# Routed experts: rows sorted by expert through DRAM, and tiles of one expert each

### What is the reference?

```python
def _L1_ffn_ref(x, gate_w, expert_w):          # x 16x64x512, gate_w 512x8, expert_w 8x512x512
    E = gate_w.shape[-1]
    logits = jnp.einsum('bsh,he->bse', x, gate_w)
    topv, topi = jax.lax.top_k(logits, 2)
    w = jax.nn.softmax(topv, axis=-1)
    onehot = jax.nn.one_hot(topi, E, dtype=x.dtype)
    w_e = jnp.einsum('bske,bsk->bse', onehot, w)
    return jnp.einsum('bsh,eho,bse->bso', x, expert_w, w_e)
...
x = x + _L0_xattn_ref(_layernorm(x), ctx, ...)
x = x + _L0_ffn_ref(_layernorm(x), ...)
x = x + _L1_xattn_ref(_layernorm(x), ctx, ctx, ...)
x = x + _L1_ffn_ref(_layernorm(x), gate_w, expert_w)
```

### What was edited?

Each row is entered once for each of its two experts in a list sorted by expert, and TensorE works through the list in tiles of 128 rows that belong to one expert; 23 tiles are enough for any routing. The normed rows are kept in row form (`norm.rows`, eight tiles). From the counts of rows by expert (matmuls with a triangle and with ones) VectorE gives every entry a slot. GpSimd scatters the normed rows into a DRAM tensor `slots`, in which each expert has room for 1,024 rows and which is filled with zeros during the window attention. VectorE also makes a plan: for each of the 23 tiles its expert and the row in `slots` where it begins. ScalarE fetches the rows of a tile, TensorE transposes them, ScalarE and VectorE split them, and TensorE multiplies them with the one expert. VectorE copies the product out, it is stored to a DRAM tensor `outs`, and when all are stored GpSimd gathers two rows for each row of `X`, which VectorE weights and adds. Expert weights lie in a ring of four (`W`), which holds weights of the gated part and of the cross attention earlier; experts 4 to 7 are split by GpSimd alone. The core of the diff; the lines removed are those of the routed part above.

```diff
+CAP = BATCH * SEQ
+SLOT_TILES = 2 * CAP // P + EXPERTS - 1
+RING = 4
...
+    def row(self, t, slot):
+        return self.rows[t if len(self.rows) == TT else slot]
...
+                sp.wait_ge(S["zeroed"], 2)
+                sp.wait_ge(S["const_loaded"], 16)
+                for e in range(EXPERTS):
+                    sp.dma_start(d["slots"][e * CAP:(e + 1) * CAP, :].rearrange("(a p) e -> p a e", p=P),
+                                 blank[:].unsqueeze(1).broadcast_to([P, CAP // P, E])).then_inc(S["const_loaded"], 16)
                 ffn.first_loads(sp)
+                sp.wait_ge(S["const_loaded"], 16 + 16 * EXPERTS)
...
-        self.wq = [sb(f"ca_wq{part}", [P, 2, EC, QC], F32R) for part in ("h", "l")]
+        self.wq = [sh.W[:, 0:2, part] for part in range(2)]
+        self.wo = [sh.W[:, 2:4, part] for part in range(2)]
...
+    EARLY, LATE = range(TT - 2), range(TT - 2, TT)
+    CHUNKS = EXPERTS * EC
+    XR, YR, RAW = 3, 3, 4
...
+                for k in range(EC, CHUNKS):
+                    if k >= EC + RAW:
+                        sp.wait_ge(S["w_split"], k - RAW + 1)
+                    e, p = k // EC, k % EC
+                    sp.dma_start(raw[:, k % RAW, :], d["experts"][e, p * P:(p + 1) * P, :]).then_inc(raw_loaded[k % RAW], 16)
...
+                def logits(tiles):
+                    for t in tiles:
                         tok = slice(t * P, (t + 1) * P)
                         for c in range(EC):
-                            last = mm3(nc, D[:, t % 4, :], sh.NTh[:, c, tok], sh.NTl[:, c, tok],
-                                       w[0][:, par, c, :], w[1][:, par, c, :], c == 0, c == EC - 1)
-                        last.then_inc(S["d_mm"], 1)
-                pipeline(pe, step, *STEPS)
+                            last = mm3(nc, LG[tiles is LATE][:, t, :], sh.NTh[:, c, tok], sh.NTl[:, c, tok],
+                                       gw[0][:, c, :], gw[1][:, c, :], c == 0, c == EC - 1)
+                        last.then_inc(S["lg_mm"], 1)
...
+                def turn(j):
+                    pe.wait_ge(row_loaded[j % XR], 16 * (j // XR + 1))
+                    if j >= 2:
+                        pe.wait_ge(S["x_lo"], j - 1)
+                    for c in range(EC):
+                        last = nc.tensor.transpose(T[j % 2][:, c * P:(c + 1) * P], xr[:, j % XR, c * P:(c + 1) * P], ident)
+                    last.then_inc(S["x_tr"], 1)
+                pe.wait_ge(S["planned"], 1)
+                turn(0)
+                for j in range(SLOT_TILES):
+                    if j + 1 < SLOT_TILES:
+                        turn(j + 1)
+                    at_ring = pe.value_load(plan[0:1, 0, j:j + 1], min_val=0, max_val=RING - 1)
+                    need = pe.value_load(plan[0:1, 1, j:j + 1], min_val=EC, max_val=CHUNKS)
+                    pe.wait_ge(S["x_lo"], j + 1)
+                    if j >= 4:
+                        pe.wait_ge(S["y_copied"], j - 3)
+                    pe.wait_ge(S["w_split"], need)
+                    place_of = slice(j % TT * P, (j % TT + 1) * P)
+                    for c in range(EC):
+                        hi, lo = (W[:, bass.ds(at_ring, 1), part, c, :].rearrange("p a n -> p (a n)") for part in range(2))
+                        last = mm3(nc, D[:, j % 4, :], sh.NTh[:, c, place_of], sh.NTl[:, c, place_of], hi, lo,
+                                   c == 0, c == EC - 1)
+                    last.then_inc(S["d_mm"], 1)
...
+                def expert_high(e):
+                    for p in range(EC):
+                        k = e * EC + p
+                        act.wait_ge(raw_loaded[k % RAW], raw_turn(k))
+                        nc.scalar.activation(W[:, place(e), 0, p, :], raw[:, k % RAW, :], ACT.Copy).then_inc(S["w_hi"], 1)
+                def fetch(j):
+                    act.wait_ge(S["planned"], 1)
+                    if j >= XR:
+                        act.wait_ge(S["x_tr"], j - XR + 1)
+                    start = act.value_load(plan[0:1, 2, j:j + 1], min_val=0, max_val=EXPERTS * CAP - P)
+                    act.dma_start(xr[:, j % XR, :], d["slots"][bass.ds(start, P), :]).then_inc(row_loaded[j % XR], 16)
+                def keep(j):
+                    act.wait_ge(S["y_copied"], j + 1)
+                    act.dma_start(d["outs"][j * P:(j + 1) * P, :], yr[:, j % YR, :]).then_inc(kept[j % YR], 16)
+                for t in LATE:
                     norm.root(act, t, t % 2)
-                for t in REST:
-                    norm.high(act, t, NT_BANKS[t % 2])
-                for half in range(2):
-                    act.wait_ge(S["lgT_mm"], half + 1)
-                    nc.scalar.activation(lgT[:, half * TT * P // 2:(half + 1) * TT * P // 2], LGT[:, half, :],
-                                         ACT.Copy).then_inc(S["lgT_copied"], 1)
-                act.wait_ge(S["chain"], 1)
-                nc.scalar.activation(e2[:], e2[:], ACT.Exp).then_inc(S["exped"], 1)
-                def step(n, u, e):
-                    p, par = u % TT, (u // TT + 1) % 2
-                    if live(n + AHEAD, UNITS) and p < EC:
-                        act.wait_ge(raw_loaded[p % 2], 32 * e + 16 * (p // 2 + 1))
-                        if p == 0 and (not isinstance(n, int) or n >= TT):
-                            act.wait_ge(S["d_mm"], TT * e)
-                        nc.scalar.activation(w[0][:, par, p, :], raw[:, p % 2, :], ACT.Copy).then_inc(S["w_hi"], 1)
-                pipeline(act, step, *STEPS)
+                for t in LATE:
+                    norm.high(act, t, T[t % 2])
+                for e in (1, 2, 3):
+                    expert_high(e)
+                act.wait_ge(S["weighed"], 1)
+                nc.scalar.activation(e2[:], e2[:], ACT.Exp).then_inc(S["weighed"], 1)
+                act.wait_ge(S["scattered"], 32 * TT)
+                for j in range(XR):
+                    fetch(j)
+                for j in range(SLOT_TILES):
+                    act.wait_ge(S["x_tr"], j + 1)
+                    if j >= TT:
+                        act.wait_ge(S["d_mm"], j - TT + 2)
+                    nc.scalar.activation(sh.NTh[:, :, j % TT * P:(j % TT + 1) * P], T[j % 2].rearrange("p (c n) -> p c n", c=EC),
+                                         ACT.Copy).then_inc(S["x_hi"], 1)
+                    if j + XR < SLOT_TILES:
+                        fetch(j + XR)
+                    if j >= 2:
+                        keep(j - 2)
+                keep(SLOT_TILES - 2)
+                keep(SLOT_TILES - 1)
...
+                def expert_low(e):
+                    for p in range(EC):
+                        k = e * EC + p
+                        gp.wait_ge(S["w_hi"], k - EC + 1)
+                        nc.gpsimd.tensor_tensor(W[:, place(e), 1, p, :], raw[:, k % RAW, :], W[:, place(e), 0, p, :].bitcast(F32),
                                                 ALU.subtract).then_inc(S["w_split"], 1)
-                pipeline(gp, step, *STEPS)
+                def scatter(tiles):
+                    gp.wait_ge(S["slot_ready"], 1 if tiles is EARLY else 2)
+                    for t in tiles:
+                        for k in range(2):
+                            gp.indirect_dma_start(d["slots"], bass.IndirectOffsetOnAxis(ap=slot[:, t, k:k + 1], axis=0),
+                                                  norm.rows[t], None).then_inc(S["scattered"], 16)
+                nc.gpsimd.memset(spare[:, 0:1], 0.0).then_inc(S["w_split"], EC)
+                nc.gpsimd.memset(spare[:, 1:2], 0.0).then_inc(S["d_mm"], 1)
+                expert_low(1)
+                scatter(EARLY)
+                expert_low(2)
+                scatter(LATE)
+                expert_low(3)
+                for e in range(RING, EXPERTS):
+                    gp.wait_ge(S["planned"], 1)
+                    done = gp.value_load(free_at[0:1, e - RING:e - RING + 1], min_val=1, max_val=SLOT_TILES + 1)
+                    gp.wait_ge(S["d_mm"], done)
+                    gp.sem_inc(S["planned"])
+                    for p in range(EC):
+                        k = e * EC + p
+                        gp.wait_ge(raw_loaded[k % RAW], raw_turn(k))
+                        nc.gpsimd.tensor_copy(W[:, place(e), 0, p, :], raw[:, k % RAW, :]).then_inc(S["w_hi"], 1)
+                    expert_low(e)
+                for j in range(SLOT_TILES - YR, SLOT_TILES):
+                    gp.wait_ge(kept[j % YR], 16 * (j // YR + 1))
+                gp.wait_ge(S["slot_ready"], 3)
+                for t in range(TT):
+                    for k in range(2):
+                        n = 2 * t + k
+                        if n >= RAW:
+                            gp.wait_ge(S["combined"], n - RAW + 1)
+                        gp.indirect_dma_start(raw[:, n % RAW, :], None, d["outs"],
+                                              bass.IndirectOffsetOnAxis(ap=out_slot[:, t, k:k + 1], axis=0)).then_inc(fetched[n % RAW], 16)
...
+                norm.pair_by_vector(vec, LATE)
```

(128 more changed lines are left out.)

189 lines of the change are left out of this document (106 added, 83 removed).

### What does the profiler show before the change?

How to read it: one execution, slowest core, us unless ns; L and a number is a source line. 1 busy time by engine, 2 the same in 40 slices (tenths; PEclk the granted TensorE clock), 3 DMA queues, 4 the chain that set the end, 5 groups by cost and what they waited for, 6 DMA issues and landing times. The chain is left out here.

```text
span 1225.3 us, 23905 instructions
## 1 busy us (share of the span) xinstructions
PE 1136.3 (93%) x9182; PEld 916.8 (75%) x9182; DVE 728.4 (59%) x1526; ACT 343.0 (28%) x800; POOL 487.3 (40%) x518
## 2 busy tenths in 40 slices
PE   6686776999999889999999999999999998999998
PEld 3343444788888688888888888888888875788887
DVE  5799999454444675665655656656566566522222
ACT  3545542322222332222222222222222224110100
POOL 0665564152213345445454454544544420221310
PEclk9768665899999989999999999999999998999999
DMA  6000000321111021101011010110111000121111
GB/s 203 2 3 1 0 3 2 79 86 52 46 31 37 18 79 34 45 27 53 26 33 48 26 52 27 44 35 27 50 28 27 10 1 18 39 65 35 51 34 68
DMA packets 40988, 47.36 MB, mean 39 GB/s; under 512 B 8968, under 2 KB 22408, under 8 KB 40904
## 3 DMA queue, kind: packets, MB, share of 16 engines
q1 hardware_dynamic: 40488, 45.09, 12.5%
q0 software_dynamic: 416, 1.05, 0.3%
HBM read 44.03 MB, written 2.10 MB: 38 GB/s over the span
## 5 line engine op out<-in xcount | busy, mean ns | idle before, releaser
L102 PE MATMUL PS<-NTl,ca_wqh 128*128 128x256 f32 x512 | 144.4, 282 | 0.0
L101 PE MATMUL PS<-NTh,ca_wqh 128*128 128x256 f32 x512 | 144.3, 282 | 0.0
L103 PE MATMUL PS<-NTh,ca_wql 128*128 128x256 f32 x512 | 144.3, 282 | 0.0
L1339 DVE TENSOR_REDUCE ca_su<-room 128x4 f32<-128x256 f32 x64 | 26.8, 419 | 155.3 <-ACT room L1267 155.3
L1619 DVE SCALAR_TENSOR_TENSOR X<-PS,rf_we,X 128x512 f32<-128x512 f32 x64 | 47.8, 750 | 118.9 <-PE PS L103 118.9
L1368 DVE TENSOR_TENSOR room<-PS,ca_sinT 64x512 f32<-64x512 f32 (+1 forms) x192 | 115.1, 599 | 2.6
L101 PE MATMUL PS<-ca_woh,ca_aTh 128*128 128x512 f32 x256 | 108.2, 423 | 3.2 <-DVE X L1356 3.1
L103 PE MATMUL PS<-ca_woh,ca_aTl 128*128 128x512 f32 x256 | 103.3, 404 | 0.0
L102 PE MATMUL PS<-ca_wol,ca_aTh 128*128 128x512 f32 x256 | 102.5, 400 | 0.0
L103 PE MATMUL PS<-ca_wqh,NTl 128*128 128x512 f32 x256 | 100.9, 394 | 0.0
L102 PE MATMUL PS<-ca_wql,NTh 128*128 128x512 f32 x256 | 100.3, 392 | 0.0
(11 more groups left out here) (180 smaller groups left out, 2775.0 us busy)
## 6 DMA issues: line engine op xcount, KB each, us to landing
ca_raw<-in_L_Wq SPq DMA_DIRECT2D x32, 256.0 KB, 2.7
ca_raw<-in_L_Wo SPq DMA_DIRECT2D x32, 256.0 KB, 2.6
ca_raw<-in_experts SPq DMA_DIRECT2D x32, 256.0 KB, 2.6
room<-in_L_Wg SPq DMA_DIRECT2D x10, 256.0 KB, 2.7
room<-in_L_Wu SPq DMA_DIRECT2D x10, 256.0 KB, 3.0
room<-in_L_Wd SPq DMA_DIRECT2D x10, 256.0 KB, 3.7
ca_kvraw<-in_L_Wk SPq DMA_DIRECT2D x8, 256.0 KB, 3.4
ca_kvraw<-in_L_Wv SPq DMA_DIRECT2D x8, 256.0 KB, 3.7
```

Of the source, the lines that this page charges most:

```text
L101: nc.tensor.matmul(out, l_hi, r_hi, start=first, stop=False)
L102: nc.tensor.matmul(out, l_hi, r_lo, start=False, stop=False)
L103: return nc.tensor.matmul(out, l_lo, r_hi, start=False, stop=last)
L1339: nc.vector.reduce_sum(su[:, w, :], sm[:, w, :, :], AX_X).then_inc(S["summed"], 1)
```

### What were the times without the change?

| What | Value |
|---|---|
| Median of three runs | 1229.55 us (1228.13 to 1231.02) |
| Span of the profiled execution | 1225.3 us |
| PE (TensorE matmuls) busy | 1136.3 us (93%) |
| DVE (VectorE) busy | 728.4 us (59%) |
| ACT (ScalarE) busy | 343.0 us (28%) |
| POOL (GpSimd) busy | 487.3 us (40%) |
| DMA | 47.36 MB, mean 39 GB/s |

### What did the forecast say?

The prediction took TensorE to set the pace of the routed stage. 93 us gained in the tiles, less 35 ahead and 25 behind, is 33 us: from 1229.6 to about 1197 us, range 1172 to 1228 in 8 cases of 10.

### Faster or slower?

The kernel now needs 1.7% less time.

| | Before | After |
|---|---|---|
| Median of four runs each | 1229.76 us (1228.13 to 1231.02) | 1208.48 us (1207.54 to 1208.99) |
| Ratio, with its 95% interval | | 0.9831 (0.9817 to 0.9845) |
| Span of the profiled execution | 1225.3 us | 1206.8 us (its own time 1208.61) |

The kernel is 1.7% faster, 21.3 us by the medians and 18.5 us by the two profiled spans. First the page of after: the engines' busy times, the granted clock and the DMA share in slices of 30.2 us, and the fetches of the tiles' rows (count, KB each, median us to landing).

A forecast was written before the change was run, and what follows sets the result against it.

The forecast's parts named there:

- TensorE sets the pace, 64 units of 2.75 us become 23 tiles of 3.6 us, a gain of 93 us: Routed stage: about 176 us of expert matmul units become 83 us, each tile adding four shorter transposes and two register loads.
- The first expert matmul comes about 46 us after the last attention add: Ahead of the tiles: choice, slots, scatters, landing and fetch put the first expert matmul near 1081 us, 35 us later.
- GpSimd's fixed order sets the head: Ahead of the tiles: expert 1's split, twelve scatters, expert 2's split, four scatters, one after another until about 1072 us.
- The tail is some 28 us, 25 lost: Behind the tiles: copy and store 3.5 us, sixteen gathers 21, last addition and store 3.5, where 3 us stood.
- The zero fill costs nothing: Under the window attention: filling 16.8 MB with zeros is free because the DMA engines are nearly idle there.
- The strongest way to slower: the lower clock through all tiles: TensorE idles some 30 us, then stays at the lower clock: 23 tiles of about 6.5 us, about 1264 us; slower 0.13.

### Why was the prediction right in direction and range, and where it missed?

The forecast was 1197 us in a range of 1172 to 1228; measured were 1208.48 us, a gain of 21.3 us where 33 were forecast. In what follows the head runs from the last attention add to the first expert matmul, the tiles to the last product ready, and the tail from there to the end. **The main cause of the outcome:** 23 tiles in place of 64 units took 100.2 us off TensorE's path, and 77.4 us of it were given back at the two ends, where no expert matmul runs (head 57.4 us in place of 10.6, tail 33.8 in place of 3.2). Some 42 us of that are thirty-two indirect transfers that GpSimd issues one after another (sixteen scatters at 1.26 us, sixteen gathers in 21.9 us); the rest is the logits, the choice and the slots, expert 2's split in the middle of the scatters (4.9 us), and landings. With half of the transfers left out the kernel took 1190.31 us, 18.2 us less (its head kept some 2.7 us because the first fetch came to wait for the plan on VectorE); with the same number and half of the bytes in each, only 5.9 us less (1202.63).

Point by point:

- *TensorE sets the pace, 64 units of 2.75 us become 23 tiles of 3.6 us, a gain of 93 us.* The mechanism held. A tile takes 3.20 us, the twelve matmuls and 0.44 us of transposes; no time of the register loads shows between them. The gain was 100.2 us, 7 more than forecast.
- *The first expert matmul comes about 46 us after the last attention add.* The order of the work was right: logits, choice, slots, twelve scatters, expert 2, four scatters, landing, fetch. The size was not: 57.4 us, the largest miss. This term of the sum, 35 us lost, measured 46.8. Three things make up the 11.3 us between 46.1 and 57.4. The early slots were ready 21.8 us after the add and not 14.1, since the logits, matmuls of only eight columns, took 12.5 us, 4.5 of them because the granted clock fell to its lower level (1.2 GHz) during them, and choice, ranks and slots took 8 us from the copy of the logits on, where the forecast had the choice done by then and left 3.4 us; that is 7.7 us. The scatters were priced at their busy time of 0.95 us without the 0.30 us of pause after each; that is 4.8 us, and 2.1 us are left of it when the wait for expert 1's split, which the forecast had counted, is taken off. From the last scatter to the first matmul it was 10.5 us and not 9, 1.5 us; the forecast's own items for this (two landings of 2.7 us, transpose and split 2) make 7.4 and not 9.
- *GpSimd's fixed order sets the head.* Shown: with the four late scatters moved ahead of expert 2's split the head was 5.1 us shorter, for 4.9 us of work moved, and the kernel took 1202.59 us, 5.9 less.
- *The tail is some 28 us, 25 lost.* It was 33.8, 30.6 lost. The last product's copy and store took 3.6 us to the first gather, and the sixteen issues spread over 21.9 us, both as forecast (3.5 and 21). From the last issue to the end it was 8.3 us and not 3.5: the last gather's own landing had been left out (4.2 us from its issue to the last additions). With half of the bytes the tail was 29.0 us: 4.8 us are what full rows add on the way. Eight buffers in place of four did not measurably help (1206.91 us).
- *The zero fill costs nothing.* Not borne out: the forecast had nothing ahead of the last attention add, which stood 4.3 us later than before the change. About 2 us of this are the fill's place. From the second to the fifth addition of the window attention it took 15.7 us before, 17.5 to 18.1 us in all six kernels with the fill from 7.5 us on, and 15.7 us with the fill put off to 93.9 us and the gated part's first loads ahead of it. That kernel took 1206.54 us, which the times alone do not tell from 1208.48. The other 2.4 us lie ahead of the first addition, where the granted clock from 10 to 20 us was 0.75 and then 0.57 in place of 1.00; what made it fall is open.
- *The strongest way to slower: the lower clock through all tiles.* Half of it came true. The clock was at its lower level from the logits on, and TensorE restarted with matmuls 0.43 us apart. It rose within the first tile, and the price there was about 2.3 us (5.0 us for its twelve matmuls, against 2.75).

The granted clock of the full change shows that last point. Each row is a stretch of 15 us with the busy time and count of TensorE's matmuls, its weight loads, VectorE, ScalarE and GpSimd, then the clock as a share of 2.4 GHz, the DMA share and GB/s:

```profile
1030.00:1045.00 15.00, 12.74 (x68) 10.17 (x67) 8.03 (x23) 2.48 (x8) 0.13 (x2) 0.84 0.24 75
1045.00:1060.00 15.00, 14.29 (x68) 13.89 (x67) 5.29 (x28) 3.27 (x6) 4.00 (x4) 0.50 0.10 30
...
1090.00:1105.00 15.00, 10.55 (x38) 8.15 (x39) 2.77 (x4) 1.79 (x3) 1.05 (x1) 0.62 0.47 152
1105.00:1120.00 15.00, 14.11 (x73) 11.54 (x72) 8.82 (x15) 2.93 (x5) 8.15 (x10) 1.00 0.73 223
```

From 1045 us to 1060 the engine is busy for 14.29 of 15 us and its clock is 0.50, the lower level; from 1090 to 1105, where the tiles begin, it is 0.62 on average, and after that 1.00.

In the sum by the spans: 100.2 less 46.8, less 30.6, less 4.3 is 18.5 us, where the forecast had 93 less 35 less 25.

For how such rows are read, the Trainium skill, on its page Perfetto Trace Analysis, under "DMA Instruction — SWDGE (GPSIMD)", says that the profiled end of such a DMA is when the last descriptor has been generated, not when the data has moved. The traces agree: 0.96 us of busy time for a scatter of 2 KB rows, and 0.96 us for one of 1 KB rows. So the pace of the scatters is the issue and not the transfer.

### What carries over to other kernels?

Cutting the matmuls of a routed layer to the chosen experts pays only what is left after the sort, and the sort's price is counted in indirect transfers more than in bytes: here 32 of them and the steps around them took back 77 of 100 us. Give these issues an engine queue with nothing else in it until the last is out, price each by its step from start to start and not by its busy time, and look for useful work for TensorE beside them (not tried here). A stage that was dense before should be forecast with three terms, head, body and tail, since the body's gain was forecast within 7 us here and the two ends were missed by 17.

### What did the runs show of the hardware that was not expected?

- **Two small operations of VectorE stood still under a run of GpSimd work.** In the kernel with half of the transfers, an operation on 128x64 elements with both inputs in SBUF, the on-chip memory, 0.22 us with all transfers, took 5.47 us while GpSimd ran four subtractions back to back (4.92 us), and a scaling of 128x23 elements, 0.19 us with all transfers, took 5.59 us under the next four (4.91 us). Between the two runs, while GpSimd issued two indirect transfers, eight operations of VectorE went through at their usual speed. Both held operations ended within 0.1 us of the end of GpSimd's run. The Trainium skill, on its page SBUF — State Buffer, under "Who interferes with whom", has a VectorE instruction with two SBUF inputs contend with a GpSimd instruction that reads SBUF, and the one that issues later wait for the whole of the other. For the first operation the trace agrees that there was a wait, but it lasted for four instructions, 5.47 us, and not for one of 1.2 us; and by its record the operation began 0.47 us before the first of them, so which issued first the trace does not settle.
- **The clock fell under an engine that did not stop.** From 1040.3 us on TensorE issued the logits' matmuls of eight columns, one every 0.11 us without a gap; at about 1043.4 us the step became 0.21 us, the granted clock was 0.50 from there, and it stayed so for the remaining 44 of 72. The kernel before made the same logits with 512 columns at a time, 24 matmuls 0.23 us apart, at 1.00.
- **Fetches of plain rows were slow at the start.** The first three fetches of a tile's rows (256 KB each) kept TensorE waiting until 1093.2 us, 4.4 us after the first was issued at 1088.8, against a median landing of 3.1 us for all 23 (4.3 us for the first five).
